# Two small first loads on ScalarE's queue instead of SyncE's, and one folding matmul moved ahead of the first token coefficients

### What does this kernel compute?

```python
U = (mu @ W_dec + b_dec).reshape(B, IN_DIM + 1, K)      # B=128, IN_DIM=128, K=30, mu is 64 wide
param = jnp.einsum('bik,kj->bij', U, V)
...
# x (128, 32, 128) goes through param, the experts (W1, W2), the embedding mix and the gated net
```

### What was edited?

The loads of the column of ones and zeros (`gap`) and of muT leave SyncE's program and stand first in ScalarE's, so W_dec is the first load SyncE issues, and ScalarE's other first loads follow the two. In TensorE's order A0 stands before tm0 instead of behind it. A step `filler` is defined, but no order names it, so it adds no instruction.

```diff
         ORDER = {
             "PE": (
-                (0, "tm0 A0 tm1 gm0 sq0 A1 A2 tm2 tm3 gx0 sq1 A3 ...
+                (0, "A0 tm0 tm1 gm0 sq0 A1 A2 tm2 tm3 gx0 sq1 A3 ...
...
         # SyncE
-            load(gap[:, KA + 2 * KR + 1:KA + 2 * KR + 3], A["keepP"][0:2, 0:2].unsqueeze(0).broadcast_to([MU, 2, 2]), ld_wd)
-            load(muT[:, :], A["cond_512T"].unsqueeze(1).broadcast_to([MU, 2, B]), ld_wd)
             load(Wd[:, :], A["W_dec"][:, 0:KR * D].rearrange("m (h c) -> m h c", h=2), ld_wd)
             load(keep[0][:, :], A["xT"][:, 0:T], x_in[0])
             load(W1T[:, :], A["W1T"], ld_W1T)
...
         # TensorE
+            def filler():
+
+                pe.matmul(OACC[:, :], Uall[:, 0:P], Uall[:, 0:T], start=True, stop=True)
...
         # ScalarE
+            load(gap[:, KA + 2 * KR + 1:KA + 2 * KR + 3], A["keepP"][0:2, 0:2].unsqueeze(0).broadcast_to([MU, 2, 2]), ld_wd)
+            load(muT[:, :], A["cond_512T"].unsqueeze(1).broadcast_to([MU, 2, B]), ld_wd)
             load(wd_u, A["W_dec"][:, KR * D:KR * (D + 1)].unsqueeze(1).broadcast_to([MU, 2, KR]), ld_wu)
             load(bdec, A["b_dec"][:, 0:KR * D].rearrange("o (i k) -> (o i) k", k=KR), ld_bd)
             load(Vk[:, :], A["V"], ld_v)
```

More of the change, by code:

```diff
@@ L795, in low @@
                 pe.transpose(FB[0][0:1, 0:P], lowm[:, NPIECE:NPIECE + 1], ident).then_inc(low_row, 1)
-            steps = {"low": lambda i: low(), "br": lambda i: None, "B": B_, "H": H_, "O": O_, "XT": XT, "Tt": Tt, "Ts": Ts, "Th": Th, "Z": Z, "Y": Y, "YT": YT,
+            def filler():
+                pe.matmul(OACC[:, :], Uall[:, 0:P], Uall[:, 0:T], start=True, stop=True)
+            steps = {"low": lambda i: low(), "fi": lambda i, n: filler(), "br": lambda i: None, "B": B_, "H": H_, "O": O_, "XT": XT, "Tt": Tt, "Ts": Ts, "Th": Th, "Z": Z, "Y": Y, "YT": YT,
                      "F": partial(F, PASSES), "Fr": partial(F_tail, PASSES, TAIL["r"]), "Fp": partial(F_tail, PASSES, TAIL["p"]),
```

### Where does the old version spend its time?

One profiled execution on the slowest core, in us unless ns is written; L12 is line 12 of the kernel. 1 busy time (PEld: TensorE's weight loads), 2 busy tenths in 40 slices (PEclk: granted clock), 3 DMA queues, 4 the chain that ended last, 5 costly groups with the idle time before them and its releaser, 6 DMA issues.

```text
span 430.6 us, 5742 instructions
## 1 busy us (share of the span) xinstructions
PE 412.8 (96%) x1804; PEld 270.1 (63%) x1804; DVE 313.0 (73%) x656; ACT 291.9 (68%) x518; POOL 115.1 (27%) x122
## 2 busy tenths in 40 slices
PE   6988999999999999999999999999999999898995
PEld 3755555545566765776567655776577657677774
DVE  4897899988995587658866757677963798656643
ACT  3687867877756864677646784786578475757653
POOL 0048102443525610244153000457035031110000
PEclk9996899999999999999999999999999999999999
DMA  6986547553443341334530260336402210000000
GB/s 232 356 355 210 140 102 193 138 171 105 128 124 107 107 129 50 105 73 107 141 99 32 57 164 0 89 69 175 153 0 65 73 56 0 2 0 24 2 24 27
DMA packets 30216, 45.07 MB, mean 105 GB/s; under 512 B 3717, under 2 KB 22634, under 8 KB 29674
## 3 DMA queue, kind: packets, MB, share of 16 engines
q1 hardware_dynamic: 25792, 32.88, 26.6%
q0 software_dynamic: 3584, 10.49, 7.5%
q10 hardware_dynamic: 810, 1.33, 0.9%
HBM read 40.68 MB, written 4.03 MB: 104 GB/s over the span
## 4 chain that ended last, share of the span: by engine, by line
PE 77%; DVE 9%; DMA 6%; issue 3%; ACT 3%; SPq 1%; POOL 1%; DVEq 0%; ACTq 0%; POOLq 0%
PE bank L752 21%; PE bank L650 20%; PE bank L788 7%; PE bank L698 7%; PE bank L642 5%; PE bank L737 5%; DMA gwbs<-gate_w 3%; PE bank L666 2%; PE bank L705 2%; DMA t_split<-tsS 2%; PE bank L830 2%; PE bank L777 1%; DMA Wd<-W_dec_in 1%; SPq L417 1%; PE bank L711 1%
## 5 line engine op out<-in xcount | busy, mean ns | idle before, releaser
L650 PE MATMUL bank<-mG,W 128*128 128x512 f32 x256 | 121.4, 600 | 0.2 <-DVE mG L1186 0.2
L897 ACT ACTIVATE mG<-bank,keepP 128x512 f32<-128x512 f32 x128 | 85.2, 687 | 29.3 <-PE bank L642 19.1
L1460 POOL TENSOR_TENSOR rstd<-ve,mhalf 128x4 f32<-128x4 f32 x24 | 32.7, 1364 | 206.3 <-DVE ve L1201 206.2
L1186 DVE TENSOR_TENSOR mG<-mG,gwbs 128x1024 f32<-128x1024 f32 x64 | 77.3, 1218 | 3.0 <-DMA gwbs<-gate_w 2.5
L650 PEld LDWEIGHTS bank<-mG,W 128*128 128x128 f32 x256 | 48.0, 192 | 40.0 <-issue 35.6
L642 PE MATMUL bank<-ts,A 96*128 96x512 f32 x128 | 64.5, 546 | 1.4 <-DVE A L1308 0.7
L962 ACT ACTIVATE G<-bank,keepP 128x512 f32<-128x512 f32 x48 | 32.1, 691 | 27.9 <-PE bank L752 27.8
L1441 POOL DMA_INDIRECT gp<-pgb_in,ixall x32 | 35.7, 1114 | 26.6 <-issue 9.2
L752 PE MATMUL bank<-hB_h,h2w_h 128*128 128x512 f32 x96 | 39.8, 414 | 0.0
L752 PE MATMUL bank<-hA_h,h1w_h 128*128 128x512 f32 x96 | 38.7, 403 | 0.0
L1444 POOL DMA_INDIRECT gcm<-ctm,ixcm x32 | 35.4, 1108 | 9.7 <-issue 9.4
(11 more groups left out here) (241 smaller groups left out, 775.8 us busy)
## 6 DMA issues: line engine op xcount, KB each, us to landing
gwbs<-gate_w SPq DMA_DIRECT2D x32, 512.0 KB
keep<-xT_in SPq DMA_DIRECT2D x8, 256.0 KB, 6.1
outT<-keep SPq DMA_DIRECT2D x8, 256.0 KB, 2.0
t_split<-tsS SPq DMA_DIRECT2D x7, 192.0 KB
ts<-t_split SPq DMA_DIRECT2D x7, 192.0 KB
W1T<-W1T_in SPq DMA_DIRECT2D x1, 1024.0 KB, 10.5
W<-W2T_in SPq DMA_DIRECT2D x1, 1024.0 KB, 13.3
hs<-h1T_in SPq DMA_DIRECT2D x1, 1024.0 KB, 11.6
```

The source lines that it names most:

```text
L650: mm = pe.matmul(OACC[:, :], W2[:, e * HC + c, :], mG[n % NMG][:, c, :], start=False, stop=(e == E - 1 and c == HC - 1))
L897: act.activation(mG[e % NMG][:, c % HC, :], HM[n % 2][:, :], ACT.Gelu, bias=b1c[:, c:c + 1]).then_inc(m_gelu, 1)
L1186: dve.tensor_tensor(mine, mine, gate.unsqueeze(1).broadcast_to([P, HC, TT, P]), ALU.mult).then_inc(m_q, 1)
L1460: step(pool.tensor_tensor(rstd[:, n, :], ve[:, n, :], mhalf[:, :], ALU.pow))
```

### How long did it take before?

| | before |
|---|---|
| median of 3 runs | 433.07 us |
| the profiled execution's own time | 432.53 us |
| its span | 430.6 us |
| TensorE matmul busy | 412.8 us (96%) |
| VectorE busy | 313.0 us (73%) |
| ScalarE busy | 291.9 us (68%) |
| GpSimd busy | 115.1 us (27%) |
| mean granted TensorE clock | 0.988 |

### What did the forecast say?

The prediction took the opening to hang on W_dec, with TensorE nearly full behind it to the end. It took the 1.0 us counted at the start off 433.07 us, giving 432.1 us, range 430.0 to 434.0.

### Did it help?

New time over old: 1.0088, so slower.

The changed kernel takes 437.08 us (median of 6 runs, 434.54 to 437.83), the kernel before 433.01 us (median of 6). The ratio is 1.0088, with a 95% interval of 1.0058 to 1.0117: slower by 4.1 us between the medians (3.8 us by the ratio), where a gain of 1.0 us was forecast. The profiled execution took 434.54 us with a span of 432.7 us; it is the fastest of the six, at a mean granted clock of 0.988, and the other five ran at 0.974 to 0.982. So the traced execution shows less of the loss than the median.

The account below looks back on a forecast made before the run.

Parts of the forecast that it names:

- W_dec early: Kernel start: W_dec's load begins about 1.6 us earlier and still lands last, near 6.4 us instead of 8.03.
- b_dec will hardly land earlier: ScalarE's queue: b_dec's last piece, awaited until 12.4 us before Uall is written, gains hardly anything behind two more loads.
- the gain of 1.0 us: ScalarE's Uall writes: 4.0 us from 12.4 us on, ending near 16.8 instead of 17.8; 1.0 of 1.6 us counted.
- the strongest way to end slower: Start: W_dec and W1T issued earlier hold back ScalarE's queue; b_dec near 14 us, start slips 1.5 us, kernel 434.6 us.
- The clock: The 0.50 granted clock between 36 and 40 us might go, returning at most half of 8 us.
- A0 into the gap: TensorE's 0.91 us wait for Uall: A0's two matmuls, 1.10 us together, go there, bringing 0 to 0.3 us.
- The later part just shifts: Behind the start, TensorE is nearly full to the end and just shifts: 433.07 - 1.0 = 432.1 us.

### Why was the prediction wrong?

**The main cause.** Two small loads moved from the front of SyncE's queue to the front of ScalarE's turned around the order of two large ones. Before, earlyP (657.5 KB, ScalarE's) was issued at 3.24 us and W1T (1 MB, SyncE's) at 3.63; after, W1T at 2.34 and earlyP at 4.75. earlyP then took 11.1 us instead of 8.3, and the last 0.1 KB of b_dec, behind it on its queue, landed at 16.5 us instead of 12.4. Nothing of Uall, the decoder's output, can be written without it, and `ub`, the first operation behind Uall, started at 20.76 us instead of 17.84. With only W1T issued later, at 6.63 us, b_dec landed at 11.05 us and the kernel took 430.6 us instead of 437.1. With only the small piece of b_dec issued ahead of the large loads of its queue, it took 432.9 us. With W_dec still first but the two small loads right behind it on SyncE's queue, which puts the two large loads back in their old order, it took 432.6 us; so W_dec's earlier issue is not the cause.

**W_dec early: right in time.** The prediction had W_dec and its two small loads complete near 6.4 us instead of 8.03, with W_dec the last of them. Masking began at 6.60 us. The profile puts the end of that wait down to muT and not to W_dec, but the three loads share a semaphore, so which came last is not known. What the prediction built on the head start, that ScalarE's writes of Uall end near 16.8 us, also held once b_dec was not late: with W1T issued later and b_dec there at 11.05 us, `ub`, which stands right behind them, started at 16.31 us.

**"b_dec will hardly land earlier", and so at 12.4 us: the step that failed.** The sum for the gain of 1.0 us let ScalarE write Uall from 12.4 us on. It took the landing as fixed, from the row of before in which both engines wait for b_dec, and put the two extra issues ahead of it and SyncE's earlier traffic at nothing. b_dec landed at 16.5 us. The row said that this load was the last one needed; that made its queue the one not to push back. The landing moved by 4.1 us, of which 1.5 us is later issue and 2.6 us a longer way. The two parts are not two costs that add: with the late issue kept and W1T taken out of the way, the landing is even 1.4 us earlier than before. What the late issue would cost with W1T issued at its old 3.63 us was not run. The prediction named this mechanism as the strongest way to end slower, with b_dec near 14 us and 434.6 us for the kernel. That was 1.6 and 1.5 us of delay where 4.1 and 4.1 came, and its 434.6 us was left outside the stated range, which ended at 434.0.

The Trainium skill, page "DMA: Bandwidth & Descriptors", section "Issuing engines are not separate DMA queues", says that loads started from different engines run on the same DMA engines and interleave. The traces agree: earlyP, on ScalarE's queue, took 11.1 us with SyncE's W1T issued 2.4 us ahead of it and 6.3 us with W1T issued 2.0 us behind it. The section "Queues, rings and completion order" of the same page says that within one queue an engine consumes descriptors in order. This agrees with 0.1 KB landing at 16.5 us behind earlyP (15.9 us) and by 11.3 us when issued ahead of it.

**The clock: only the favourable side was counted.** The prediction held that the half clock at 36 to 40 us might vanish and give back up to 4 us. It stayed, shorter and 4 us later, and a second dip came: TensorE had nothing to do from 15.03 to 18.76 us, and the clock granted at 20 to 24 us was 0.57. In this execution the two weigh as much as the one before (0.87 on average from 20 to 60 us in both), so its loss goes with the late load: `ub` started 2.9 us late, work 50 us into the kernel 2.4 us, and the whole is 2.0 us longer (434.54 against 432.53 us). The median lost 4.1 us. The rest seems to go with the clock: the one run of the changed kernel at a mean clock of 0.988 took 434.54 us, and the five at 0.974 to 0.982 took 435.91 to 437.83; the runs of before, timed beside the experiments, lie at 0.980 to 0.992. With TensorE kept busy for 3.6 us of the wait the kernel took 435.0 us, 2.5 us above the before timed beside it, where the moved loads alone stood 4.8 us above. b_dec also landed 0.2 to 0.6 us earlier in its trace. So it is likely, but not isolated, that the clock makes up the difference between the 2.0 us of the trace and the 4.1 us of the median; how the loss splits, and why the dips fall elsewhere from run to run, stays open.

**A0 into the gap: right, as far as it can be told.** It was given 0 to 0.3 us. Moved alone, the kernel took 433.2 us against 432.5, ratio 1.0021 (0.9995 to 1.0047); with the loads moved and A0 left in its old place it took 437.4 us. It neither helped nor caused the loss.

**The later part just shifts: right.** From the first pair of the experts' gating products behind 50 us to the end, the span has 380.3 us before and 380.0 after.

### What carries over to other kernels?

A load on a second queue is not free: whatever already stands there moves back, and the other queue's bulk moves forward in the same stroke. Before moving one, find the load that is waited for last, and see which large transfers will now be issued ahead of it on either queue. Here it was enough to issue the 30 numbers that are needed at 12 us ahead of 755 KB of their own queue, which undid the loss (432.9 us), or to issue the megabyte that is needed only at about 16 us behind the loads that are needed sooner, which made the kernel faster than before the change (430.6 us).

### What did the runs show of the hardware that was not expected?

- Of two large loads on different queues, the one issued first gained, and the other lost, much more than the difference in issue time: W1T issued 1.3 us earlier landed 3.0 us earlier, and earlyP issued 1.5 us later landed 4.3 us later. Even a 15 KB load, the last columns of W_dec on ScalarE's queue, took 8.4 us instead of 2.2, now issued at 2.07 us behind W_dec's issue instead of at 0.74 ahead of it. With W1T issued later it took 5.5 us, so W1T is only a part of that.
- A wait may cost twice. After 3.73 us without a matmul TensorE was granted half the clock, 1.2 of 2.4 GHz, in most of the stretch from 20 to 24 us (mean 0.57), though it was busy again from 18.76 us on. With work put into the wait this dip was gone in the one execution profiled, but another stood at 24 to 28 us (mean 0.64), so that the wait alone makes the dip is not shown.
- The same kernel spread over 3.3 us (434.54 to 437.83), along with its mean granted clock (0.988 to 0.974). Only one execution of each kernel was traced. In these eight the part behind a gating product that starts at 52 to 58 us takes 376.3 to 377.4 us, so they differ mostly in what comes before it.
